# A perceiver layer on one core: first expert's weights and a part of the scatter moved into the routing, the next tile's turn moved two blocks on

## The chip, the cores and the metric

The kernel runs on one core of one Trainium2 chip. The metric is the device time of one execution in microseconds (us). Several executions are timed; the profile shows one of them.

## What is computed

One layer on 32 sequences of 32 tokens of 512 numbers (1,024 tokens), all in float32: a cross attention, a gated delta rule over the tokens of each sequence, and a mixture of experts, each on the layer norm of x and each added to x. The change lies almost wholly in the last part:

```python
x = x + xattn(layernorm(x), ctx, mask)          # 16 heads, 257 context rows
x = x + delta_rule(layernorm(x))                # 16 heads, two states, 32 steps
# mixture of experts, 8 experts, F = 1408, the best 2 for each token
probs = softmax(layernorm(x) @ router_w)
w, idx = top_k(probs, 2); w = w / sum(w)
gate, up = xn @ gate_proj[e], xn @ up_proj[e]   # for each chosen expert e
x = x + sum_e w_e * ((silu(gate) * up) @ down_proj[e])
```

## The kernel before

**Stages.** A stage is a block in which each engine (PE, ACT, DVE, POOL, SP) has its own list of instructions, tied by semaphores. A block ends with a barrier: each engine drains, and none goes on before all have. In order: layer norm (L105), the queries (L280), attend (L355), second norm (L170), then project, recurrence and outputs of the delta rule, a third layer norm (L105 again), `route` (L1327) and `experts` (L1463). `attend` alone takes its semaphores from `cleared_semaphores` (L53), which at its end clears them on POOL, gives them back (L62), and adds one more barrier (L63).

**Routing.** `route` finds each token's two experts and numbers the token-expert pairs so that each expert's pairs fill tiles of 128 rows; there are 23 tiles (`TILES`), the last of them partly empty. The result is `slot` (the row of each pair; the DVE line L1414 writes it), `hot` (a 0/1 matrix that picks the rows of the first tile, L1416 and L1419) and `tile_expert` (each tile's expert, and whether it differs from the tile before). SP loads only the router's matrix here, POOL only writes constants.

**Experts.** POOL scatters the normed tokens to a scratch tensor in memory, `x_slots`, with 16 indirect DMAs (L1646; 128 rows each), one per rank and group of 128 tokens. SP loads each tile's 128 rows back (`xs`, L1471), and where the expert changes its weights, in three groups of up to 512 columns (L1478 gate and up, L1485 down; the load is issued with the condition `fresh`). The load of tile s+1 begins when the last `down` of tile s-1 is done. Tile 0 is the exception: PE gets its rows with 64 matmuls against `hot` (`pick_first`, L1511), and SP reads its expert from `tile_expert` and loads the weights first; the rows of tile 1 come after them.

A tile has six blocks (`NB`) of 256 columns of F, the last of 128; n counts the blocks of all tiles. Products are taken in three matmuls of parts (hi and lo of each operand). For block n:

- ACT copies the weights to `gh` (L1609, three blocks ahead), DVE makes `gl` as the rest (L1674, two blocks ahead). `gh` and `gl` have four buffers.
- PE does gate_up(n) (L1541 to L1543, 12 matmuls), then down(n-2) (L1564), then turn_h(n-1) (L1551, transposes).
- ACT does `silu` (L1622) and DVE multiplies by up (`hid`, L1707); ACT copies the turned `hid` to `hT` (L1633).
- In the third block of a tile (n % NB == 2) PE turns the next tile's rows behind turn_h (`turn_x`, L1528, four transposes), ACT takes them as `xh` (L1591) and DVE the rest as `xl` (L1665). The next tile's first gate_up waits for `xl`.
- When a tile's last down is done, in the second block of the next, ACT copies `y` out (L1597) and stores it.

At the end POOL gathers each token's rows from the stored `y` (L1657), DVE adds them to x (L1694) and adds the last tile's part from PE (L1721).

Each engine follows its own list in order, so an instruction that waits holds all behind it on that engine. The order in which ACT and DVE start the first tile stands here:

```python
split_gate_up(0)      # ACT: gh(0)          # DVE: split_gate_up(0), split_x(0),
take_x(0)             # ACT: xh of tile 0   #      split_gate_up(1), and then per block
split_gate_up(1)                            #      hid(n), split_gate_up(n + 2)
split_gate_up(2)
```

Of the kernel before, what the change touches and what calls it, by code (L numbers as in the profile page):

```python
# [19 lines left out]
P = 128  # L20
# [1282 lines left out]
def route(nc, d, ps, xnT, weight, slot, slot_f, slot_w, tile_expert, column, hot):  # L1303


    with ExitStack() as ctx:
# [17 lines left out]
        counted, ranked, numbered = sem("counted"), sem("ranked"), sem("numbered")  # L1324
        wide = lambda ap: ap[:, :, None].to_broadcast([P, NT, E])
        N_CONSTS = 4 + E + NT + (E - 1) + TILES
        with nc.Block() as block:  # L1327
            @block.sync
            def _(sp):
                sp.dma_start(router[:, :, :], d["router_w"].rearrange("(k p) e -> p k e", p=P)).then_inc(w_in, 16)  # L1330

            @block.gpsimd
            def _(pool):
                nc.gpsimd.memset(ones_m[:, :], 1.0).then_inc(consts, 1)
                nc.gpsimd.memset(lower8[:, :, :], 0.0).then_inc(consts, 1)
                pool.wait_ge(consts, 2)
# [33 lines left out]
            def _(dve):  # L1370
# [35 lines left out]
                link(red(tiles[:, :], over[:, :, :], AX.X, ALU.add))  # L1406
                link(tt(cube[:, :, :], tiles[:, None, :].to_broadcast([P, E, E]), lower8[:, :, :], ALU.mult))
# [6 lines left out]
                nc.vector.tensor_copy(slot[:, :], slot_f[:, :, :].rearrange("p r t -> p (r t)"))  # L1414
# [16 lines left out]
def experts(nc, d, ps, ident, x_nat, xn3, slot, slot_f, slot_w, tile_expert, column, hot, out):  # L1431
# [4 lines left out]
    with ExitStack() as ctx:  # L1436
        sb = lambda name, shape, dt=F32: ctx.enter_context(nc.sbuf_tensor(name, shape, dt))
        sem = lambda name: ctx.enter_context(nc.semaphore(name))
        w_gu, w_d = sb("w_gu", [P, KC, 2, F]), sb("w_d", [P, FC, C])
# [10 lines left out]
        scattered, place_done, p_turned, p_copied, added, f_done, f_added, own = (  # L1450
            sem("scattered"), sem("place_done"), sem("p_turned"), sem("p_copied"), sem("t_added"), sem("f_done"), sem("f_added"), sem("e_own"))
        x_in, gu_in, d_in = [sem(f"xs_in{i}") for i in range(3)], [sem(f"gu_in{g}") for g in range(3)], [sem(f"d_in{g}") for g in range(3)]
# [6 lines left out]
        STEPS = TILES * NB  # L1459
        width = lambda b: min(BLK, F - b * BLK)  # L1460
        group = lambda g: slice(g * 2 * BLK, min((g + 1) * 2 * BLK, F))

        with nc.Block() as block:  # L1463
            @block.sync
            def _(sp):
                def load_x(s):
                    if s == 1:
                        sp.wait_ge(scattered, 16 * 2 * NT)
                    if s >= 4:
                        sp.wait_ge(x_turned, s - 2)  # L1470
                    sp.dma_start(xs[s % 3][:, :], d["x_slots"][s * P:(s + 1) * P, :]).then_inc(x_in[s % 3], 16)  # L1471

                def load_gate_up(s, e, g):
                    if s:
                        sp.wait_ge(gl_done, (s - 1) * NB + 2 * g + 2)
                    cols = group(g)
                    for n, src in enumerate(("gate_proj", "up_proj")):
                        sp.dma_start(w_gu[:, :, n, cols],  # L1478
                                     d[src][bass.ds(e, 1), :, cols].rearrange("a (k p) f -> p (a k) f", p=P), cond=fresh).then_inc(gu_in[g], 16)

                def load_down(s, e, g):
                    if s:
                        sp.wait_ge(d_done, (s - 1) * NB + 2 * g + 2)
                    rows = group(g)
                    sp.dma_start(w_d[:, rows.start // P:rows.stop // P, :],  # L1485
                                 d["down_proj"][bass.ds(e, 1), rows, :].rearrange("a (c p) n -> p (a c) n", p=P), cond=fresh).then_inc(d_in[g], 16)

                for s in range(TILES):
                    e = sp.value_load(tile_expert[0:1, 0, s:s + 1], min_val=0, max_val=E - 1)
                    fresh = sp.value_load(tile_expert[0:1, 1, s:s + 1], min_val=0, max_val=1)  # L1490
                    if 0 < s < TILES - 1:
                        load_x(s + 1)
                    load_gate_up(s, e, 0)
                    load_gate_up(s, e, 1)
                    load_down(s, e, 0)
                    load_gate_up(s, e, 2)
                    load_down(s, e, 1)
                    load_down(s, e, 2)
                    if s == 0:
                        load_x(1)  # L1500
                for t in range(NT):
                    sp.wait_ge(f_added, t + 1)
                    sp.dma_start(out.rearrange("b n c -> (b n) c")[t * P:(t + 1) * P, :], x_nat[:, t, :]).then_inc(stored, 16)
                sp.wait_ge(stored, 16 * NT)

            @block.tensor
            def _(pe):
# [61 lines left out]
                for n in range(STEPS + 2):  # L1569
# [6 lines left out]
                    if n % NB == 2 and n // NB + 1 < TILES:  # L1576
# [11 lines left out]
            def _(act):  # L1588
# [23 lines left out]
                split_gate_up(0)  # L1612
                take_x(0)
                split_gate_up(1)
                split_gate_up(2)
                for n in range(STEPS + 2):
# [18 lines left out]
                    if n % NB == 2 and n // NB + 1 < TILES:  # L1635
# [7 lines left out]
            def _(pool):  # L1643
                for r in range(2):
                    for t in range(NT):
                        nc.gpsimd.indirect_dma_start(  # L1646
                            out=d["x_slots"], out_offset=bass.IndirectOffsetOnAxis(ap=slot[:, r * NT + t:r * NT + t + 1], axis=0),
                            in_=xn3[:, t, :], in_offset=None).then_inc(scattered, 16)
# [13 lines left out]
            def _(dve):  # L1662
# [35 lines left out]
                split_gate_up(0)  # L1698
                split_x(0)
                split_gate_up(1)  # L1700
                for n in range(STEPS + 1):
# [7 lines left out]
                    if n + 2 < STEPS:  # L1709
                        split_gate_up(n + 2)  # L1710
                    if n % NB == 2 and n // NB + 1 < TILES:
# [12 lines left out]
def perceiver_layer(nc, d, out):  # L1724
    with ExitStack() as ctx:
# [19 lines left out]
        with nc.sbuf_tensor("xn3", [P, NT, C], F32) as xn3, nc.sbuf_tensor("hot", [P, NT, P], F32) as hot:  # L1745
            with nc.sbuf_tensor("xnT3", [P, KC, TOK], F32) as xnT:
                layer_norm(nc, "n3_", x_nat, xnT, ident, ps, xn=xn3)
                route(nc, d, ps, xnT, weight, slot, slot_f, slot_w, tile_expert, column, hot)
            experts(nc, d, ps, ident, x_nat, xn3, slot, slot_f, slot_w, tile_expert, column, hot, out)
# [39 lines left out]
```

## Time and profile before

| what | us |
|---|---|
| median of 3 runs | 1919.16 |
| the runs | 1918.14, 1919.16, 1923.44 |
| the profiled execution, its own time | 1923.16 |
| its span, first to last instruction | 1921.4 |
| the routing's block, first issue on SP to PE's first matmul behind it | 1221.2 to 1253.9 |
| one tile behind the first, from turn to turn (1430.03 to 1456.89) | 26.86 |
| PE busy in the span | 1551.8 (81%) |
| DVE busy | 1198.6 (62%) |
| ACT busy | 711.2 (37%) |
| POOL busy | 94.7 (5%) |

The page shows one execution. Its times count from the first instruction; the time of the execution lies 1.8 us above the span. An engine is busy while it executes; a wait at a semaphore is idle time, and the profile names what ended it (the releaser). PE is TensorE's matmul side and PEld its weight load, DVE VectorE, ACT ScalarE, POOL GpSimd, SP the engine that issues most DMAs. A name with a q (SPq, POOLq) is the engine's sequencer. L1541 is line 1541 of the kernel before.

### The profile page before, as it was taken

To read this page: it belongs to the slowest core of one execution; us is meant where nothing else is said; L and a number is where in the kernel's file an instruction comes from. 1 tells how busy PE (TensorE), PEld (TensorE's weight loads), DVE (VectorE), ACT (ScalarE), POOL (GpSimd) and SP (SyncE) were. 2 spreads that over 40 slices of the span, in tenths; PEclk is the share of its full clock that TensorE was granted. 3 is DMA by queue.
4 is the path that set the end of the run, shared out by engine and by line. 5 is a ranking of instruction groups with operands and counts; after the bars stand their busy time and mean duration, and the time that the engine had idled before them with its cause. 6 is when DMAs were issued, how large, how long until landed. Compare 5 with 4: busy or idle time off the path is not lost. (4 is left out here: it accounts for less than half of the span.)

```text
span 1921.4 us, 22239 instructions
## 1 busy us (share of the span) xinstructions
PE 1551.8 (81%) x7255; PEld 1150.9 (60%) x7255; DVE 1198.6 (62%) x2627; ACT 711.2 (37%) x1361; POOL 94.7 (5%) x261
## 2 busy tenths in 40 slices
PE   7999999999799999229300079569999999999998
PEld 3888888888677777103100078546666666666664
DVE  4366556655422977999999746445565555555555
ACT  2333333333244454201000222134555555555552
POOL 0000000000000000003111200030000000000003
PEclk9999999999799999659755569679999999999999
DMA  3211011100214513540100132074515505235104
GB/s 116 77 34 33 16 33 33 33 16 16 66 52 67 93 61 32 92 154 22 44 0 0 45 87 50 1 279 175 184 58 203 195 19 203 105 121 178 37 17 137
DMA packets 116152, 152.93 MB, mean 80 GB/s; under 512 B 47072, under 2 KB 67936, under 8 KB 116064
## 3 DMA queue, kind: packets, MB, share of 16 engines
q1 hardware_dynamic: 110336, 137.68, 24.1%
q0 software_dynamic: 2560, 8.39, 1.3%
q10 hardware_dynamic: 3168, 5.77, 0.8%
q8 instruction: 45, 0.74, 0.2%
q14 instruction: 43, 0.35, 0.1%
HBM read 250.25 MB, written 31.33 MB: 147 GB/s over the span
## 5 line engine op out<-in xcount | busy, mean ns | idle before, releaser
L1674 DVE TENSOR_TENSOR gl<-w_gu,gh 128x2048 fp32r<-128x2048 f32 x138 | 290.8, 2107 | 16.3 <-ACT gh L1609 16.2
L1609 ACT CAST gh<-w_gu 128x2048 fp32r<-128x2048 f32 x138 | 242.3, 1756 | 60.9 <-DMA w_gu<-in_up_proj 50.9
L1564 PE MATMUL bank<-w_d,hT 128*128 128x512 f32 x506 | 244.0, 601 | 11.7 <-ACT hT L1633 11.7
L1541 PE MATMUL bank<-gh,xh 128*128 128x512 f32 (+1 forms) x552 | 219.4, 397 | 11.6 <-DVE xl L1665 9.8
L1707 DVE TENSOR_TENSOR hid<-silu,bank 128x256 f32<-128x256 f32 x138 | 55.1, 399 | 262.6 <-ACT silu L1622 262.6
L1543 PE MATMUL bank<-gh,xl 128*128 128x512 f32 (+1 forms) x552 | 207.4, 376 | 0.0
L1542 PE MATMUL bank<-gl,xh 128*128 128x512 f32 (+1 forms) x552 | 207.2, 375 | 0.0
L1170 PE MATMUL bank<-o_v,xnT 128*128 128x64 f32 x256 | 36.1, 310 | 178.7 <-DMA o_v<-scratch_v_rows 178.7
L1564 PEld LDWEIGHTS bank<-w_d,hT 128*128 128x128 f32 x506 | 92.1, 190 | 86.1 <-issue 55.8
L1170 PEld LDWEIGHTS bank<-o_v,xnT 128*128 128x128 f32 x256 | 35.8, 227 | 179.5 <-DMA o_v<-scratch_v_rows 179.5
L1622 ACT ACTIVATE silu<-bank 128x256 f32<-128x256 f32 x138 | 50.5, 366 | 212.7 <-PE bank L1543 212.7
L1541 PEld LDWEIGHTS bank<-gh,xh 128*128 128x128 f32 x552 | 105.1, 190 | 33.0 <-DVE xl L1665 10.0
L997 PE MATMUL bank<-w_kg,xnT 128*128 128x512 f32 x128 | 60.8, 619 | 74.7 <-DMA bg_row<-in_bg 74.7
L538 DVE COPY probT<-bank 128x512 f32<-128x512 f32 x64 | 41.2, 683 | 127.3 <-PE bank L420 127.3
L1543 PEld LDWEIGHTS bank<-gh,xl 128*128 128x128 f32 x552 | 104.9, 190 | 19.6
L1542 PEld LDWEIGHTS bank<-gl,xh 128*128 128x128 f32 x552 | 105.4, 191 | 14.7
L1005 ACT ACTIVATE r_root<-r_nm 128x8 f32<-128x8 f32 x32 | 6.7, 208 | 274.6 <-DVE r_nm L1083 274.6
L485 ACT ACTIVATE prob<-bank,neg_max 128x257 f32<-128x257 f32 x128 | 59.0, 474 | 86.0 <-DVE neg_max L520 86.0
L997 PEld LDWEIGHTS bank<-w_kg,xnT 128*128 128x128 f32 x128 | 23.7, 195 | 110.2 <-DMA bg_row<-in_bg 74.9
L1053 DVE TENSOR_TENSOR r_prod<-r_gram,r_pr 128x512 f32<-128x512 f32 (+23 forms) x158 | 83.7, 549 | 0.0
L431 PE MATMUL bank<-probT,xv 128*128 128x128 f32 x512 | 65.7, 283 | 17.8 <-DVE o_masked L540 17.8
L369 PE MATMUL bank<-xa_wkv_hi,ctx_hi 128*128 128x512 f32 x192 | 79.0, 411 | 0.6 <-PEq L280 0.6
(293 smaller groups left out, 3073.1 us busy)
## 6 DMA issues: line engine op xcount, KB each, us to landing
w_gu<-in_gate_proj SPq DMA_DIRECT2D x46, 1024.0 KB
w_gu<-in_up_proj SPq DMA_DIRECT2D x46, 1024.0 KB
w_d<-in_down_proj SPq DMA_DIRECT2D x46, 1024.0 KB
w_gu<-in_gate_proj SPq DMA_DIRECT2D x23, 768.0 KB
w_gu<-in_up_proj SPq DMA_DIRECT2D x23, 768.0 KB
w_d<-in_down_proj SPq DMA_DIRECT2D x23, 768.0 KB
ctx_raw<-in_ctxT SPq DMA_DIRECT2D x32, 385.5 KB, 3.8
scratch_gram<-gram SPq DMA_DIRECT2D x8, 768.0 KB, 3.5
```

The source lines that it names most:

```text
L369: pe.matmul(bank, hi(k), other_hi(k), start=(k == 0), stop=False)
L431: mm = pe.matmul(ps[7][:, cols], val[s][:, m, cols], probT[s][:, m, cols], start=(m == 0), stop=(m == 1))
L485: nc.scalar.activation(prob[s][:, c, :], ps[c][:, 0:M], ACT.Exp, bias=neg_max[s][:, c:c + 1], accum_out=total[s][:, c:c + 1]).then_inc(exp ...
L997: pe.matmul(ps[n % 8], xnT[:, k, t * P:(t + 1) * P], wg[:, k, hf * 512:(hf + 1) * 512], start=(k == 0), stop=False)
L1053: ins = tt(parts[x][:, a], G[:, :, lo:hi, 2, 0:cols], bc(pr[nxt % 2][:, a, :, None, 0:cols], [SG, hi - lo, cols]), ALU.mult)
L1170: mm = pe.matmul(ps[O_BANK + 2 * s + h // 8][:, (h % 8) * DK:(h % 8 + 1) * DK], outw[s][:, h, :], v_row[s][:, h, :], start=True, stop=True)
L1541: pe.matmul(bank, xh[s % 2][:, k, :], hi, start=(k == 0), stop=False)
L1542: pe.matmul(bank, xh[s % 2][:, k, :], lo, start=False, stop=False)
L1543: mm = pe.matmul(bank, xl[s % 2][:, k, :], hi, start=False, stop=(k == KC - 1))
L1564: mm = pe.matmul(bank, hT[n % 2][:, c, :], w_d[:, b * (BLK // P) + c, :], start=(b == 0 and c == 0), stop=(b == NB - 1 and c == cs[-1]))
L1609: nc.scalar.copy(gh[n % RING][:, :, :, 0:bw].rearrange("p k a f -> p (k a) f"), w_gu[:, :, :, b * BLK:b * BLK + bw].rearrange("p k a f -> ...
L1674: nc.vector.tensor_tensor(gl[n % RING][:, :, :, 0:bw].rearrange("p k a f -> p (k a) f"), w_gu[:, :, :, b * BLK:b * BLK + bw].rearrange("p ...
```

## The change

1. Where the first tile's expert came from `tile_expert`, it is now always expert 0: `route` sets the number of expert 0's tiles to at least one, with one more small DVE operation on the way to `slot`.
2. The weights of the first tile (expert 0) are loaded by SP in the routing's block, behind the router's matrix. `w_gu`, `w_d` and their semaphores are made outside for that. In the experts' block SP begins with the rows of tile 1, then goes on with tile 1 as before.
3. POOL issues the first five (`AHEAD`) of the 16 scatters in the routing's block, once `slot` is known (`slots_known`), and the other eleven in the experts' block.
4. ACT and DVE split the first three blocks of weights ahead of the first tile's rows; before, DVE made the third behind the first `hid`.
5. The next tile's rows are turned in the fifth block of a tile (`TURN_AT = 4`) on PE, ACT and DVE.
6. `cross_attention` takes its semaphores from `cleared_semaphores` too, so a clear and a barrier end it.

```diff
@@ cross_attention
-        sem = lambda name: ctx.enter_context(nc.semaphore(name))
+        sem = ctx.enter_context(cleared_semaphores(nc))
...
+AHEAD = 5
+
+def scatter(nc, d, xn3, slot, n):
+    return nc.gpsimd.indirect_dma_start(out=d["x_slots"], out_offset=bass.IndirectOffsetOnAxis(ap=slot[:, n:n + 1], axis=0),
+                                        in_=xn3[:, n % NT, :], in_offset=None)
+
+def load_first_expert(sp, d, w_gu, w_d, gu_in, d_in):
+    groups = weight_groups()
+    for part, g in (("gu", 0), ("gu", 1), ("d", 0), ("gu", 2), ("d", 1), ("d", 2)):
+        cut = groups[g]
+        if part == "gu":
+            for n, src in enumerate(("gate_proj", "up_proj")):
+                sp.dma_start(w_gu[:, :, n, cut], d[src][0:1, :, cut].rearrange("a (k p) f -> p (a k) f", p=P)).then_inc(gu_in[g], 16)
+        else:
+            sp.dma_start(w_d[:, cut.start // P:cut.stop // P, :],
+                         d["down_proj"][0:1, cut, :].rearrange("a (c p) n -> p (a c) n", p=P)).then_inc(d_in[g], 16)
@@ route: SP, POOL, DVE
                 sp.dma_start(router[:, :, :], d["router_w"].rearrange("(k p) e -> p k e", p=P)).then_inc(w_in, 16)
+                load_weights(sp)
...
+                pool.wait_ge(slots_known, 1)
+                for n in range(AHEAD):
+                    scatter(nc, d, xn3, slot, n).then_inc(scattered, 16)
...
                 link(red(tiles[:, :], over[:, :, :], AX.X, ALU.add))
+                link(nc.vector.tensor_scalar(tiles[:, 0:1], tiles[:, 0:1], 1.0, None, ALU.max))
...
-                nc.vector.tensor_copy(slot[:, :], slot_f[:, :, :].rearrange("p r t -> p (r t)"))
+                nc.vector.tensor_copy(slot[:, :], slot_f[:, :, :].rearrange("p r t -> p (r t)")).then_inc(slots_known, 1)
@@ experts: SP
-                for s in range(TILES):
+                load_x(1)
+                for s in range(1, TILES):
...
-                    if 0 < s < TILES - 1:
+                    if s < TILES - 1:
                         load_x(s + 1)
...
-                    if s == 0:
-                        load_x(1)
@@ experts: PE, and the same condition on ACT and DVE
-                    if n % NB == 2 and n // NB + 1 < TILES:
+                    if n % NB == TURN_AT and n // NB + 1 < TILES:
                         turn_x(n // NB + 1)
@@ experts: ACT
-                split_gate_up(0)
+                for n in range(3):
+                    split_gate_up(n)
                 take_x(0)
-                split_gate_up(1)
-                split_gate_up(2)
@@ experts: POOL
-                for r in range(2):
-                    for t in range(NT):
-                        nc.gpsimd.indirect_dma_start(...)
+                for n in range(AHEAD, 2 * NT):
+                    scatter(nc, d, xn3, slot, n).then_inc(scattered, 16)
@@ experts: DVE
-                split_gate_up(0)
+                for n in range(3):
+                    split_gate_up(n)
                 split_x(0)
-                split_gate_up(1)
...
-                    if n + 2 < STEPS:
+                    if 0 < n < STEPS - 2:
                         split_gate_up(n + 2)
```

## Rows read from the trace of the kernel before

**Rows 1.** ACT's timeline, first tile: start, us, line, operation, operands, [idle before <- releaser].

```profile
1267.65 1.90 ACT L1609 CAST gh<-w_gu 128x2048 fp32r<-128x2048 f32 x1 [28.61 <-DMA w_gu<-in_up_proj]
...
1285.79 1.90 ACT L1609 CAST gh<-w_gu 128x2048 fp32r<-128x2048 f32 x1 [3.36 <-DMA w_gu<-in_up_proj]
```

**Rows 2.** SP's timeline: the first issue of expert weights.

```profile
1255.51 0.40 SPq L1478 DMA_DIRECT2D w_gu<-in_gate_proj  x1
```

**Rows 3.** PE's timeline: first pick, gate_up 0 and 3, next tile's gate_up 6.

```profile
1253.88 1.41 PE L1511 MATMUL bank<-hot,xn 128*128 128x128 f32 x5 [8.80 <-PEq L1327]
...
1272.52 0.79 PE L1541 MATMUL bank<-gh,xh 128*128 128x512 f32 x1 [9.85 <-DVE xl L1665]
...
1291.64 0.48 PE L1541 MATMUL bank<-gh,xh 128*128 128x512 f32 x1
...
1304.37 0.48 PE L1541 MATMUL bank<-gh,xh 128*128 128x512 f32 x1
```

**Rows 4.** Busy time by stretch: busy us of each engine (count), PE's granted clock, DMA.

```profile
1272.50:1277.00 4.50, 4.48 (x11) 3.51 (x12) 2.17 (x1) 0.25 (x1) 3.65 (x3) 0.50 1.04 411
```

**Rows 5.** The chain that ended last: start, us, what.

```profile
1283.47 7.72 DMA xs<-scratch_x_slots
```

**Rows 6.** DVE's timeline at the routing's end.

```profile
1247.51 0.17 DVE L1414 CAST slot<-slot_f 128x16 int32<-128x16 f32 x1
1247.59 2.35 DVE L1416 TENSOR_TENSOR hot<-slot_f,column 128x1024 f32<-128x1024 f32 x2
...
1253.12 0.22 DVE L1428 TENSOR_REDUCE slot_w<-picked 128x8 f32<-128x64 f32 x1
```

**Rows 7.** Scatters (min/median/max ns, first and last start); then POOL beside DVE.

```profile
L1646 POOL DMA_INDIRECT scratch_x_slots<-xn,slot x16: 956/960/2727, 1254.6 to 1277.1; - x16
...
1269.58 2.29 DVE L1674 TENSOR_TENSOR gl<-w_gu,gh 128x2048 fp32r<-128x2048 f32 x1 [16.24 <-ACT gh L1609]
...
1269.97 2.73 POOL L1646 DMA_INDIRECT scratch_x_slots<-xn,slot  x1 [0.30 <-issue]
```

**Rows 8.** Timeline of DVE and POOL at the kernel's end (L1657 gathers).

```profile
1896.80 1.53 DVE L1694 SCALAR_TENSOR_TENSOR x_nat<-xn,slot_w,x_nat 128x512 f32<-128x512 f32 x2
...
1897.11 1.25 POOL L1657 DMA_INDIRECT xn<-scratch_y_slots,slot  x1 [0.30 <-issue]
...
1908.06 0.94 POOL L1657 DMA_INDIRECT xn<-scratch_y_slots,slot  x1 [0.30 <-issue]
```

**Rows 9.** Source view of the experts' block: its drain on POOL, ns, first and last start.

```profile
L1463 POOLq DRAIN  x1: 9610/9610/9610, 1903.5 to 1903.5; - x1
```

**Rows 10.** Timeline of PE and DVE in a later tile, third to sixth block.

```profile
1430.03 0.60 PE L1528 MATMUL bank<-ident,xs 128*128 128x128 f32 x4
...
1430.38 0.48 PE L1541 MATMUL bank<-gh,xh 128*128 128x512 f32 x1
...
1431.28 0.69 DVE L1665 TENSOR_TENSOR xl<-bank,xh 128x512 fp32r<-128x512 f32 x1 [0.41 <-ACT xh L1591]
...
1433.21 1.88 PE L1564 MATMUL bank<-w_d,hT 128*128 128x512 f32 x4
...
1435.06 0.48 PE L1541 MATMUL bank<-gh,xh 128*128 128x512 f32 x1
...
1443.11 0.48 PE L1541 MATMUL bank<-gh,xh 128*128 128x512 f32 x1
```

**Rows 11.** Timeline of two waits for new experts' weights, in tiles 1 and 11.

```profile
1326.26 1.90 ACT L1609 CAST gh<-w_gu 128x2048 fp32r<-128x2048 f32 x1 [4.33 <-DMA w_gu<-in_up_proj]
...
1328.48 1.22 PE L1564 MATMUL bank<-w_d,hT 128*128 128x512 f32 x1 [2.31 <-ACT hT L1633]
...
1596.83 1.91 ACT L1609 CAST gh<-w_gu 128x2048 fp32r<-128x2048 f32 x1 [1.78 <-DMA w_gu<-in_up_proj]
```

**Rows 12.** Source view: PE's event at the barrier behind attend and behind the clear.

```profile
L355 PEldq EVENT_SEMAPHORE  x1: 51/51/51, 502.5 to 502.5; - x1
...
L63 PEldq EVENT_SEMAPHORE  x1: 51/51/51, 503.0 to 503.0; - x1
```

More of the change, by code:

```diff
@@ L1300, with weight_groups, route @@
            "x_slots": (TILES * P, C), "y_slots": (TILES * P, C)}
-def route(nc, d, ps, xnT, weight, slot, slot_f, slot_w, tile_expert, column, hot):
+AHEAD = 5
+def scatter(nc, d, xn3, slot, n):
+    return nc.gpsimd.indirect_dma_start(out=d["x_slots"], out_offset=bass.IndirectOffsetOnAxis(ap=slot[:, n:n + 1], axis=0),
+                                        in_=xn3[:, n % NT, :], in_offset=None)
+def weight_groups():
+    return [slice(g * 2 * BLK, min((g + 1) * 2 * BLK, F)) for g in range(-(-F // (2 * BLK)))]
+def load_first_expert(sp, d, w_gu, w_d, gu_in, d_in):
[8 more added lines that the diff above has]
+                         d["down_proj"][0:1, cut, :].rearrange("a (c p) n -> p (a c) n", p=P)).then_inc(d_in[g], 16)
+def route(nc, d, ps, xn3, xnT, weight, slot, slot_f, slot_w, tile_expert, column, hot, scattered, load_weights):
     with ExitStack() as ctx:
@@ L1449, in experts @@
         rel = sb("rel", [P, 2, NT])
-        scattered, place_done, p_turned, p_copied, added, f_done, f_added, own = (
-            sem("scattered"), sem("place_done"), sem("p_turned"), sem("p_copied"), sem("t_added"), sem("f_done"), sem("f_added"), sem("e_own"))
-        x_in, gu_in, d_in = [sem(f"xs_in{i}") for i in range(3)], [sem(f"gu_in{g}") for g in range(3)], [sem(f"d_in{g}") for g in range(3)]
+        place_done, p_turned, p_copied, added, f_done, f_added, own = (
+            sem("place_done"), sem("p_turned"), sem("p_copied"), sem("t_added"), sem("f_done"), sem("f_added"), sem("e_own"))
+        x_in = [sem(f"xs_in{i}") for i in range(3)]
         x_turned, xh_done, xl_done, gu_done, silu_done, hid_done = sem("x_turned"), sem("xh_done"), sem("xl_done"), sem("gu_done"), sem("silu_done"), sem("hid_done")
@@ L1459, in experts @@
         STEPS = TILES * NB
+        TURN_AT = 4
         width = lambda b: min(BLK, F - b * BLK)
-        group = lambda g: slice(g * 2 * BLK, min((g + 1) * 2 * BLK, F))
+        groups = weight_groups()
         with nc.Block() as block:
@@ L1473, in load_gate_up @@
                 def load_gate_up(s, e, g):
-                    if s:
-                        sp.wait_ge(gl_done, (s - 1) * NB + 2 * g + 2)
-                    cols = group(g)
+                    sp.wait_ge(gl_done, (s - 1) * NB + 2 * g + 2)
+                    cols = groups[g]
                     for n, src in enumerate(("gate_proj", "up_proj")):
@@ L1634, in _ @@
                                        ps[H_BANK + m % 2][:, 0:bw]).then_inc(hT_done, 1)
-                    if n % NB == 2 and n // NB + 1 < TILES:
+                    if n % NB == TURN_AT and n // NB + 1 < TILES:
                         take_x(n // NB + 1)
@@ L1708, in _ @@
                                                 ALU.mult).then_inc(hid_done, 1)
-                    if n + 2 < STEPS:
+                    if 0 < n < STEPS - 2:
                         split_gate_up(n + 2)
-                    if n % NB == 2 and n // NB + 1 < TILES:
+                    if n % NB == TURN_AT and n // NB + 1 < TILES:
                         split_x(n // NB + 1)
@@ L1744, in perceiver_layer @@
             delta_rule(nc, d, ps, ident, x_nat, xnT, w_kg, bias, wk_in)
-        with nc.sbuf_tensor("xn3", [P, NT, C], F32) as xn3, nc.sbuf_tensor("hot", [P, NT, P], F32) as hot:
+        with nc.sbuf_tensor("xn3", [P, NT, C], F32) as xn3, nc.sbuf_tensor("hot", [P, NT, P], F32) as hot, \
+                nc.sbuf_tensor("w_gu", [P, KC, 2, F], F32) as w_gu, nc.sbuf_tensor("w_d", [P, FC, C], F32) as w_d:
+            scattered = ctx.enter_context(nc.semaphore("scattered"))
+            gu_in, d_in = ([ctx.enter_context(nc.semaphore(f"{n}_in{g}")) for g in range(len(weight_groups()))] for n in ("gu", "d"))
             with nc.sbuf_tensor("xnT3", [P, KC, TOK], F32) as xnT:
                 layer_norm(nc, "n3_", x_nat, xnT, ident, ps, xn=xn3)
-                route(nc, d, ps, xnT, weight, slot, slot_f, slot_w, tile_expert, column, hot)
-            experts(nc, d, ps, ident, x_nat, xn3, slot, slot_f, slot_w, tile_expert, column, hot, out)
+                route(nc, d, ps, xn3, xnT, weight, slot, slot_f, slot_w, tile_expert, column, hot, scattered,
+                      lambda sp: load_first_expert(sp, d, w_gu, w_d, gu_in, d_in))
+            experts(nc, d, ps, ident, x_nat, xn3, slot, slot_f, slot_w, tile_expert, column, hot, scattered, w_gu, w_d, gu_in, d_in, out)
 def kernel(**inputs):
```

13 lines of the change are left out of this document (4 added, 9 removed).

## Prediction, made before the result was known

> **What bounds the kernel now.** I read the page first: PE is 81% busy, but the 40 slices show two low places, the delta rule and a short hole two thirds of the way through. All edits but one lie in that hole and behind it. Then I read the table of waits over the routing and the first tile, and then each engine's timeline of the same stretch, because the edits change who waits for whom there.
>
> ACT's first cast of expert weights waits 28.61 us for its load, and the cast of the third group's block waits again [rows 1]. SP issues that load at 1255.51, behind the routing [rows 2]. PE does the routing's end and picks the first rows from 1253.88, is then idle 9.85 us, starts the first gate_up at 1272.52, the fourth at 1291.64 and the next tile's first at 1304.37 [rows 3]. So the first tile lasts 50.5 us from PE's start in the stage, where a later tile takes 26.9 (table of times above). The clock row adds that the first 4.5 us of gate_up ran at 0.50, the lower level of 1.2 GHz, after the idle 9.85 us [rows 4]. In the chain the second tile's rows come 7.72 us after their issue, because they queue behind the weights [rows 5]. From then on PE sets the pace.
>
> **Weights in the routing.** From first issue to the last gate/up group it takes 1285.79 − 1255.51 = 30.3 us now [rows 1, 2]. Issued behind the router's small load at about 1221.6 (the routing begins at 1221.2, table of times), it is there by about 1252 at the same rate, with no scatter beside it. The first tile's casts then wait for nothing. The load itself costs nothing on the path: only the router's 16 KB is fetched in the routing, and it is ahead in the queue. If that cover went, each microsecond by which the router came late would count in full.
>
> **Scatter in the routing.** DVE has the slots at 1247.51 + 0.17 = 1247.7 [rows 6]. The added maximum makes it 1247.95 (0.22, like the last of [rows 6], and a short gap). DVE still has the two comparisons (2.35 us) and more until 1253.34 [rows 6], now 1253.6. POOL runs five scatters meanwhile: 0.96 us each [rows 7] plus 0.30 between them [rows 8]. But a scatter that meets a DVE operation with two inputs in SBUF is held. One begun at 1269.97 took 2.73 us and ended 0.83 us after the gl that had begun at 1269.58 for 2.29 us [rows 7]. It can get in between two such operations: a gather of 1.25 us ended at 1898.36, 0.80 after the middle of a DVE pair that ran to 1898.33 [rows 8]. In the routing the first two scatters meet comparisons of 1.2 us each and the addition behind them. I add 1.9 us for that: 1248.0 + 5 × 1.26 + 1.9 = 1256.2. Never held would be 1254.3; held until DVE's last operation, 1253.6 + 0.8 + 4 × 1.26 = 1259.4, which I lower to 1258, as the late DVE operations are only 0.2 us long.
>
> A block ends when every engine has drained. POOL's drain at the kernel's end began at 1903.51 (the source view prints 1903.5) and took 9.61 us [rows 9], so it ended at 1913.1, 4.1 us after its last gather's 1908.06 + 0.94 [rows 8]. This is the hidden price of the move: so far POOL drained right after its constants, and DVE ended the routing. Now POOL does: 1256.2 + 4.1 = 1260.3, plus 0.5 from a drained engine to PE's first matmul (1253.34 to 1253.88 now [rows 3, 6]) = **1260.8, or 6.9 us later than before**. Bounds: 0.9 us without a tail of the drain and unheld; 10 us, if the drain lasts as long as a scatter of this stage takes to land (6.4 us: the last began at 1277.1, and the rows' load was issued at 1283.47 [rows 5, 7]) and 1.3 more. I take 4.1 as the only drain behind indirect transfers in the trace.
>
> Skill check: the Trainium skill ("SBUF — State Buffer", Who interferes with whom) says that DVE with two SBUF inputs and GpSimd exclude one another, and that whoever comes first holds the pair for its whole instruction. Here POOL is indeed held, but gl lasts 2.29 us and the DVE pair 1.53 with a POOL transfer under way [rows 7, 8], so the trace shows no hold of DVE. By the rule it would be rival four below.
>
> **First tile.** From PE's start: pick_first lasts 1272.52 − 9.85 − 1253.88 = 8.8 us [rows 3]. Meanwhile ACT casts three blocks (1.90 each [rows 1]) and DVE subtracts three (2.29 each [rows 7]), done by about 8.8. From a turn's end to xl's end takes 1431.97 − 1430.63 = 1.34 us [rows 10]; gate_up begins at 10.2. Then three gate_up of 2.83 and, between them, one down with its turn of 1.85 and one turn of 0.14 [rows 10] give 10.5 us to the fourth, instead of 19.1. I see no stall in it: gl of the fourth block follows the second silu and is done some 2 us before PE asks. From the fourth gate_up to the next tile took 12.73 [rows 3]; the turn, now inside this stretch, adds 0.35 [rows 10]. Sum 10.2 + 10.5 + 13.1 = 33.8 us instead of 50.5: 16.7 gained, less 6.9 of later start: **−9.8 us**. So gate_up starts only about 1.5 us earlier (1271.0); the gain lies in the three blocks behind it.
>
> The second tile's rows: eleven scatters are left, three of them held by gl. By the durations above the last ends some 20 us after PE's start, lands 2.4 to 5.4 us later and its rows take 3 to 7.7 us, so 25 to 33 us. The turn in the fifth block comes at 10.2 + 10.5 + 4.7 + 4.7 = 30 us. Both upper values were taken with weights in the queue, which is now empty: I take 27, no wait. Had the turn stayed in the third block (20 us), PE would have waited; this is what that edit hides.
>
> **Turn in the fifth block, 22 times.** The four transposes move; PE's work is the same. In [rows 10] the fifth gate_up would start 0.35 earlier, the turn would end at 1439.75, xl at about 1441.5 (ACT's and DVE's orders: cast, hT, xh; hid, gl, xl), and the next tile's gate_up starts at 1443.11: 1.6 us to spare, cost nothing. Where a new expert is loaded, the load is issued at a fixed place of the tile before, and the fourth gate_up now comes 0.35 earlier. ACT's wait of 4.33 us reached PE with 2.31 [rows 11], so a wait above 2.0 counts; one of 1.78 [rows 11] becomes 2.13. With two that count already: **+0.8 us**.
>
> **Cleared semaphores.** A clear and a barrier end cross attention. The same pair behind attend lies between PE's barrier events at 502.5 and 503.0 [rows 12]: **+0.6 us** with rounding, on the path, since all engines wait.
>
> **Sum:** −9.8 + 0.8 + 0.6 = −8.4 us. The profiled execution took 1923.16 (span 1921.4), so 1914.8 for it. It is 4.0 us above the median of 1919.16; the runs lie at 1918 to 1919 or at 1923. The late load in [rows 11] costs 2.31 us idle and some 1.7 at the lower clock behind it, an estimate that would explain the two levels. I put the sum on the median: **1910.8 us**.
>
> **Rivals.**
> 1. POOL's drain does not hold the block (a DMA in flight need not keep an engine from draining; for the other side speaks the only such drain in the trace): the start slips 2.8 instead of 6.9 us, 1906.7.
> 2. The block ends later (10 us) and the clock is down at the first gate_up, as in [rows 4], where 11 matmuls took 4.5 us and would take half, +2.2: 1910.8 + 3.1 + 2.2 = 1916.1. Against the clock part: PE idles only 1.4 us ahead of gate_up, instead of 9.85.
> 3. The second tile's rows are late: 33 against 30 us, 1913.8. For it: SP's load waits for all sixteen scatters.
> 4. POOL holds DVE: each of three gl waits up to 0.96 us, so gl is done at 11.7 instead of 8.8, and xl, behind it in DVE's order, 2.1 us later: 1912.9.
> 5. Slower: xl comes too late in every tile, since in the fifth block ACT and DVE each do a full-width cast and subtraction ahead of it while PE has a half-width block next. 1.6 us are to spare; above them each microsecond costs 22 us. From 0.4 us over it the gain is gone; at 1.0 it is 1932.8. Against it: the spacings in [rows 10].
> 6. The change does not do what it says: if the block ended 17 us later, nothing would be gained; 1920.6. No row gives such a length.
>
> **Chances.** My forecast 0.50 (own range 1907 to 1914.5), rivals 0.12, 0.17, 0.09, 0.05, 0.05, 0.02. The range 1905 to 1917.5 takes in the first four rivals. A change below 0.3% (5.8 us, so above 1913.4) is about what this measurement cannot tell from none. Faster: 0.44 of my own, 0.12 of the first, 0.03, 0.04 and 0.03 of the next three = 0.66. Slower (above 1924.9): 0.06. Same: the rest, 0.28.
>
> **What the profile after would show.** Right: ACT's gh at the stage's start without a wait; five scatters on POOL while DVE makes its comparisons, the first two lengthened; PE's first pick at about 1260.8 with POOL's drain ending last; gate_up at 1271, the fourth at 1281.5, the next tile's at 1294.6; later tiles of 26.9 us. Wrong: PE's pick near 1256 (drain), transposes of xs with a wait for DMA in tile one, or a wait for xl at the start of tiles. The forecast fails most likely in the barrier at the routing's end, whose length rests on one drain.

## The result and the profile after

| | us | ratio to before |
|---|---|---|
| before, median of 6 runs beside it | 1919.12 (1917.75 to 1923.44) | |
| after, median of 6 runs | 1912.65 (1909.19 to 1914.48) | 0.9962 [0.9951, 0.9972] |
| after, 6 further runs, with 11 of before at 1918.15 beside them | 1910.19 (1904.14 to 1912.28) | 0.9946 [0.9931, 0.9961] |
| profiled execution, before and after | 1923.16 and 1914.48 | |

The change is faster by about 0.4% to 0.5%. Both medians lie in the forecast range, 1.9 and 0.6 us from the forecast of 1910.8. The median of all twelve runs is 1911.2.

**The routing's end.** Timelines of DVE and POOL after (start, us, line, operation, operands, idle time ahead and what ended it), answering to [rows 6, 8].

```profile
1247.66 0.17 DVE L1446 CAST slot<-slot_f 128x16 int32<-128x16 f32 x1
1247.74 2.35 DVE L1448 TENSOR_TENSOR hot<-slot_f,column 128x1024 f32<-128x1024 f32 x2
...
1253.31 0.22 DVE L1460 TENSOR_REDUCE slot_w<-picked 128x8 f32<-128x64 f32 x1
1260.18 6.70 DVE L1699 TENSOR_TENSOR gl<-w_gu,gh 128x2048 fp32r<-128x2048 f32 x3 [6.66 <-ACT gh L1638]
...
1278.98 2.28 DVE L1699 TENSOR_TENSOR gl<-w_gu,gh 128x2048 fp32r<-128x2048 f32 x1
```

```profile
1248.13 1.86 POOL L1308 DMA_INDIRECT scratch_x_slots<-xn,slot  x1 [24.71 <-DVE slot L1446]
1250.29 1.90 POOL L1308 DMA_INDIRECT scratch_x_slots<-xn,slot  x1 [0.30 <-issue]
...
1255.03 0.96 POOL L1308 DMA_INDIRECT scratch_x_slots<-xn,slot  x1 [0.30 <-issue]
...
1260.15 0.96 POOL L1308 DMA_INDIRECT scratch_x_slots<-xn,slot  x1 [0.30 <-issue]
...
1265.82 1.90 POOL L1308 DMA_INDIRECT scratch_x_slots<-xn,slot  x1 [0.31 <-issue]
...
1274.35 0.96 POOL L1308 DMA_INDIRECT scratch_x_slots<-xn,slot  x1 [0.30 <-issue]
```

The five early scatters end at 1255.99 (forecast 1256.2). The first two are held to twice their length, beside DVE's two comparisons and the addition behind them (1250.13 to 1251.36); the comparisons take 2.35 us as in [rows 6]. The next fence is the source view of the routing's block (duration in ns, first and last start): the two drains that matter. The line below them, from the scatters' own line, says how long they take to land.

```profile
L1354 POOLq DRAIN  x1: 10117/10117/10117, 1247.9 to 1247.9; - x1
L1354 DVEq DRAIN  x1: 24/24/24, 1253.8 to 1253.8; - x1
...
DMA to landing us min/median/max: 2.7/2.7/3.7
```

POOL's drain ends at 1258.0, 4.2 us behind DVE's. So POOL does end the block. But its tail behind the last scatter is 2.0 us, not the 4.1 of [rows 9]. At the median of 2.7 us the last scatter, begun at 1255.03, is there at 1257.7, so the drain ends about when it lands.

**The first tile.** PE after, answering to [rows 3], and ACT, answering to [rows 1].

```profile
1258.28 9.79 PE L1540 MATMUL bank<-hot,xn 128*128 128x128 f32 x64 [13.23 <-PEq L1354]
1269.47 0.50 PE L1570 MATMUL bank<-gh,xh 128*128 128x512 f32 x1 [1.40 <-DVE xl L1690]
...
1279.88 0.48 PE L1570 MATMUL bank<-gh,xh 128*128 128x512 f32 x1
...
1293.03 0.48 PE L1570 MATMUL bank<-gh,xh 128*128 128x512 f32 x1
```

```profile
1258.25 5.50 ACT L1638 CAST gh<-w_gu 128x2048 fp32r<-128x2048 f32 x3 [19.24 <-PEq L1354]
```

ACT starts with the block and waits for no weight. The second tile's rows are asked for long before PE turns them, here on SP's and PE's timelines. They land 2.7 to 2.9 us after their issue, with no weights in the queue, where [rows 5] has 7.72; so they are there at about 1279.9:

```profile
1277.07 2.15 SPq L1503 DMA_DIRECT2D xs<-scratch_x_slots  x2
```

```profile
1289.31 0.60 PE L1557 MATMUL bank<-ident,xs 128*128 128x128 f32 x4
```

From the pick to the next tile's gate_up takes 34.75 us instead of the 50.49 of [rows 3]. The stretches (busy time and count of each engine, granted clock, DMA) show where the pick's 9.79 us went: its first 5.0 us ran at 0.50. In the profiled execution of before, that part was 2.8 us; the last two lines are the kernel before.

```profile
1258.20:1263.20 5.00, 4.92 (x23) 4.95 (x24) 3.02 (x2) 4.95 (x3) 3.70 (x3) 0.50 0.27 105
1263.40:1268.00 4.60, 4.60 (x42) 4.48 (x41) 3.48 (x2) 0.35 (x1) 3.80 (x2) 1.00 0.29 114
1269.40:1904.00 634.60, 618.62 (x2523) 419.31 (x2523) 358.94 (x330) 338.14 (x459) 23.21 (x21) 1.00 0.35 123
```

```profile
1253.90:1256.70 2.80, 2.80 (x13) 2.80 (x14) 0.00 (x0) 0.00 (x0) 1.80 (x2) 0.50 0.14 48
1256.90:1262.70 5.80, 5.78 (x52) 5.59 (x51) 0.00 (x0) 0.00 (x0) 4.28 (x6) 1.00 0.94 301
```

PE had been idle 13.23 us ahead of the pick, 8.80 before [rows 3]. But the longer idle time is not what makes the pick longer. With no scatter ahead (under Experiments) PE is idle only 8.98 us and the pick takes 10.22:

```profile
1254.56 10.22 PE L1540 MATMUL bank<-hot,xn 128*128 128x128 f32 x64 [8.98 <-PEq L1354]
```

Turn alone, which up to here is the kernel before, has 8.79 us of idle time and a pick of 10.21. The 8.80 us of [rows 3] is the shortest pick of the fourteen profiled executions; the others take 9.59 to 10.22.

In the changed kernel gate_up waits only 1.40 us behind the pick, not 9.85. It runs at full clock from its start, where [rows 4] has 0.50, and the level does not fall again before the tail.

**A tile behind it, and the new experts.** First PE and DVE around the moved turn, answering to [rows 10]; then SP, ACT and PE at a new expert, answering to [rows 11].

```profile
1425.58 0.60 PE L1557 MATMUL bank<-ident,xs 128*128 128x128 f32 x4
...
1429.30 0.48 PE L1570 MATMUL bank<-gh,xh 128*128 128x512 f32 x1
```

```profile
1426.84 0.69 DVE L1690 TENSOR_TENSOR xl<-bank,xh 128x512 fp32r<-128x512 f32 x1
```

```profile
1440.23 0.41 SPq L1509 DMA_DIRECT2D w_gu<-in_gate_proj  x1
```

```profile
1449.59 1.90 ACT L1638 CAST gh<-w_gu 128x2048 fp32r<-128x2048 f32 x1 [3.17 <-DMA w_gu<-in_up_proj]
```

```profile
1451.82 1.98 PE L1593 MATMUL bank<-w_d,hT 128*128 128x512 f32 x4 [1.14 <-ACT hT L1661]
```

`xl` is done at 1427.53, 1.77 us ahead of the gate_up that needs it: no tile waits for it, and tiles without a new expert last 26.87 us. At a new expert ACT waits 3.17 us and PE 1.14. The table of waits (total us, times, longest) sums it up for all seven new experts, in the changed kernel and then in the kernel before.

```profile
ACT gh L1638 <- DMA w_gu<-in_up_proj: 18.6, 7, 3.5
```

```profile
ACT gh L1609 <- DMA w_gu<-in_up_proj: 14.0, 7, 4.3
```

### The profile page after: what moved, and what is told of

It reads as the page before. It is cut to its first block and busy times, and to the rows that moved or that the text cites. A ratio compares the mean times of both kernels' runs of the same rounds, so it can differ in the third digit from the quotient of the medians.

```text
span 1912.4 us, 22235 instructions
## 1 busy us (share of the span) xinstructions
PE 1549.6 (81%) x7255; PEld 1148.7 (60%) x7255; DVE 1198.2 (63%) x2628; ACT 709.9 (37%) x1361; POOL 95.9 (5%) x261
```

## Experiments

Each kernel was timed beside the kernel before; where nothing else is said, the edit is to the changed kernel. To compare traces whatever happened ahead of the experts, I cut each profiled execution at four rows: DVE's cast of `slot`, the first gate_up, ACT's copy of the first tile's `y` and of the last tile's. The times between are in us; "same, again" is the same kernel run anew. The stretches come from one execution each and the medians from all, so that of before, profiled at 1923.16, holds more than its usual last stretch. Ahead of these rows, executions differ as well: in kernels with the same code up to there, the cast of `slot` comes anywhere from 1241.86 us (none, order, early) to 1249.97 (two, order, early). A difference of a few us between medians of 4 to 12 runs can be chance of that part.

| kernel | slot to gate_up | to first y | to last y | median (runs) | ratio to before |
|---|---|---|---|---|---|
| before | 25.01 | 40.32 | 592.92 | 1919.1 | |
| changed | 21.82 | 32.03 | 595.08 | 1912.65 (6) | 0.9962 [0.9951, 0.9972] |
| same, again | 21.83 | 32.03 | 591.40 | 1910.19 (6) | 0.9946 [0.9931, 0.9961] |
| turn back | 21.61 | 32.04 | 589.09 | 1908.49 (6) | 0.9950 [0.9938, 0.9963] |
| same, again | 21.93 | 32.07 | 590.66 | 1909.43 (5) | 0.9957 [0.9944, 0.9969] |
| turn alone | 24.87 | 40.40 | 590.86 | 1919.40 (12) | 1.0006 [0.9995, 1.0017] |
| none ahead | 17.99 | 39.99 | 592.99 | 1913.16 (6) | 0.9964 [0.9951, 0.9977] |
| weights alone | 17.91 | 44.52 | 589.74 | 1916.47 (12) | 0.9984 [0.9972, 0.9996] |
| none, order | 17.75 | 33.20 | 591.64 | 1907.47 (6) | 0.9940 [0.9928, 0.9952] |
| early load | 21.75 | 32.02 | 588.44 | 1905.76 (6) | 0.9924 [0.9911, 0.9937] |
| before, early load | 25.23 | 40.13 | 587.77 | 1916.48 (12) | 0.9983 [0.9972, 0.9994] |
| two, order, early | 18.12 | 32.04 | 588.37 | 1902.30 (5) | 0.9915 [0.9902, 0.9928] |
| none, order, early | 17.67 | 33.10 | 588.41 | 1903.75 (5) | 0.9921 [0.9908, 0.9934] |
| two, order, third | 17.96 | 32.04 | 588.03 | 1898.13 (4) | 0.9889 [0.9875, 0.9903] |

**Turn back.** The turn in the fifth block only in the first tile, in the third after it.

```diff
-if n % NB == TURN_AT and n // NB + 1 < TILES:
+if n % NB == (TURN_AT if n < NB else 2) and n // NB + 1 < TILES:
```

> The changed kernel, but only the first tile turns the next rows in its fifth block; all later tiles turn them in the third again. Theory A (the moved turn makes PE's fourth gate_up 0.36 us earlier against a load issued at a fixed place, so each of seven new experts' loads reaches PE by 0.36 us more): ACT's waits at these loads shorten by about 0.36 us for the same time to land, the tiles with a load lose about 2.5 us less in all, and the time is about 1910.3 us. Theory B (the place of the turn is worth nothing; loads only landed later in the profiled execution by chance): within 0.5 us of the changed kernel's 1912.65. The start of the first tile stays at about 1258.3 and its first gate_up at 1269.5 under both.

Measured 1908.49: 4.2 us below the changed kernel by medians, 2.3 by the ratios. That is more than the 0.8 forecast for the turn, so I asked whether it was the size or chance.

**None ahead.** All scatters back in the experts' block: `AHEAD = 0`.

> The changed kernel with no scatter in the routing (AHEAD = 0); all sixteen in the experts' block. Theory A (POOL's five scatters and its drain set the routing's end): PE's first pick comes at about 1254.1 instead of 1258.3, right behind DVE's last operation, gate_up 4.2 us earlier; the last scatter ends at about 1278, the next tile's rows land at about 1283, and the turn in the fifth block at about 1284.8 does not wait: about 1908.4 us. Theory B (scattering ahead pays: without it the second tile's rows are late): PE waits for xs in the fifth block by 2 us or more, and the time is 1911 us or above.

The block's end came out as the theory has it: DVE ends it, POOL's drain is 34 ns, and gate_up comes 3.8 us sooner behind `slot`. Yet the time is that of the changed kernel, as the other theory has it, though not by the wait that it named: PE waits for no rows. The first tile is 8.0 us longer. Here are POOL's drain (source view), then SP, ACT and PE in the first tile's fifth block:

```profile
L1354 POOLq DRAIN  x1: 34/34/34, 1248.5 to 1248.5; - x1
```

```profile
1284.36 2.15 SPq L1503 DMA_DIRECT2D xs<-scratch_x_slots  x2
1286.82 0.12 SPq L1509 DMA_DIRECT2D w_gu<-in_gate_proj  x1
1287.04 0.08 SPq L1509 DMA_DIRECT2D w_gu<-in_up_proj  x1
```

```profile
1287.12 1.90 ACT L1638 CAST gh<-w_gu 128x2048 fp32r<-128x2048 f32 x1 [7.13 <-DMA w_gu<-in_up_proj]
```

```profile
1289.35 3.78 PE L1593 MATMUL bank<-w_d,hT 128*128 128x512 f32 x4 [5.10 <-ACT hT L1661]
```

ACT waits 7.13 us for weights that are already there: the second tile has the same expert, and its load is skipped by its condition. But the issue itself stands in SP's list behind the load of the second tile's rows, and that one waits for all sixteen scatters. PE stands 5.10 us for it, and from 1287.9 to 1294.5 its clock is granted at 0.50. The prediction had asked only when the rows arrive, not what waits behind their load in SP's list.

**None, order.** None ahead, and the second tile's weights placed ahead of its rows in SP's list.

```diff
+    if s == 1:
+        load_gate_up(s, e, 0)
+        load_x(1)
     if s < TILES - 1:
         load_x(s + 1)
```

> The changed kernel with no scatter ahead (as the run with none ahead) and the second tile's weight issue placed ahead of its load of rows in SyncE's order, and nothing else. Theory (with none ahead the 4 us won at the block's end were given back because the skipped weight issue stood behind the load of rows in SyncE's order): ScalarE no longer waits 7 us for weights at the second tile; what is left is a wait of TensorE for the rows of about 1 to 2 us, and the time is about 3 us under that of the run with none ahead: 1910 us. Rival (the rows themselves are what is late): the wait moves to TensorE's turn whole, 5 us or more, and the time stays at 1913 us.

1907.47, 5.7 us below the run without the reorder, where about 3 were expected. The long wait is gone; what is left is the rows' own lateness, on PE's timeline:

```profile
1285.92 0.66 PE L1560 MATMUL bank<-ident,xs 128*128 128x128 f32 x4 [0.95 <-DMA xs<-scratch_x_slots]
```

So SP's list cost 6.8 us of the first tile (39.99 to 33.20), the rows 1.2.

**Weights alone.** `AHEAD = 0` and `TURN_AT = 2`: of the moves, only the weights stay in the routing.

> Of the change only the first expert's weights in the routing and the earlier split; no scatter in the routing, and the next tile's rows turned in the third block everywhere. Theory A (the turn in the fifth block is needed to hide the rows, the scatter ahead costs more than it gives): PE's first pick at about 1254.1, first gate_up at about 1265, then PE waits some 8 us at the transposes for the second tile's rows, landing at about 1283; fourth gate_up at about 1283.5; about 1911.5 us. Theory B (the rows come early enough even for the third block): no wait there, below 1906 us.

PE waits 10.38 us at the turn in the third block:

```profile
1285.67 1.11 PE L1557 MATMUL bank<-ident,xs 128*128 128x128 f32 x4 [10.38 <-DMA xs<-scratch_x_slots]
```

The wait was expected at 8 and the time at 1911.5; the first tile lost 12.5 us against the changed kernel's and the median is 1916.47. With no scatter ahead, then, the turn in the fifth block is what lets the first tile keep its gain. Whether it is needed with five ahead is not shown: the rows land at about 1279.9 there, and a turn in the third block would stand just ahead of the fourth gate_up, at 1279.88, so it would hardly have waited. No run has five ahead and the first tile's turn in the third block.

**Early load.** The next tile's first group of gate and up weights one place earlier in SP's list.

```diff
     load_down(s, e, fresh, 1)
+    if s < TILES - 1:
+        e2, fresh2 = expert_of(s + 1)
+        load_gate_up(s + 1, e2, fresh2, 0)
     load_down(s, e, fresh, 2)
```

> The changed kernel, with the next tile's first group of gate and up weights issued on SP ahead of the tile's last load of down weights, some 8 us earlier. Theory A (the load of a new expert, issued too late, is what the later tiles lose): ACT waits for no weights at a new expert, all tiles take 26.9 us, six to seven us less than in the profiled execution of the changed kernel and about 4.5 us less in the median, 1908 us, with a spread of runs below 2 us. Theory B (the loss lies elsewhere, or the wait moves on to the second group): 1912 us, the wait found at another line.

1905.76. SP and ACT at the first new expert; this issue at 1295.21 was at 1303.62 in the changed kernel:

```profile
1295.21 0.39 SPq L1509 DMA_DIRECT2D w_gu<-in_gate_proj  x1
```

```profile
1310.47 1.89 ACT L1647 CAST gh<-w_gu 128x2048 fp32r<-128x2048 f32 x1
```

No wait for weights is left at any new expert, and first to last `y` takes 588.44 us. In the two executions of the changed kernel that stretch took 591.40 and 595.08, so of their waits about 3.0 and 6.6 us were on the path. The expected spread below 2 us did not come: the runs lie from 1900.63 to 1908.13, so the late weights are not what spreads them.

**Before, early load.** The same edit on the kernel before.

> The kernel before, with the first group of the next expert's gate and up weights issued one place earlier in SyncE's order, ahead of the last group of the down weights. It is the control for the same edit made on the changed kernel. Theory A (the late weights cost about 5.5 us in the kernel before, of which 1.3 us lie at the second tile, whose weights wait for nothing but their own transfer): no wait of ScalarE for weights at any new expert, and 3 to 5 us faster than before, about 1915 us. Rival (the early order only helps where the turn is in the fifth block): within 1 us of before.

1916.48, 2.3 us under before by the medians and 3.3 by the ratios (1.2 to 5.4): the waits are gone as well, and the 3 to 5 us expected are neither confirmed nor excluded. The profiled execution of before, which has the tile of [rows 11] at 31.1 us, is 5.2 us longer from first to last `y`.

**Turn alone.** The kernel before with only the turn moved.

> The kernel before, with nothing but the turn of the next tile's rows moved from the third block to the fifth in every tile but the first. Theory A (the moved turn is what costs at a new expert: the sequencer's order of TensorE leaves 0.4 us less between the issue of a new expert's weights and their use, and the weights land late anyway): slower than before by 2.5 to 4 us, so about 1922 us, and ScalarE's waits for the new gate and up weights grow from 14.0 us in the kernel before to about 18 us. Rival (the gain from turning back was an accident of when the transfers fell, coming from the earlier start): no change, within 1 us of before.

No difference is shown: 1919.40, between a gain of 1 and a loss of 3.3 us. ACT's waits for new weights come to 14.4 us, where the theory that the moved turn costs 2.5 us or more asked for about 18 instead of 14.0. That speaks against it, though its 2.5 us still lie in the interval. So I ran the pair of the changed kernel and the turn back a second time:

> The changed kernel itself once more, beside the kernel with the turn back in the third block, to size what the moved turn costs. The prediction put it at 0.8 us over seven new experts; the first run with the turn back was 4.2 us better by medians and 2.3 us by ratios, and the turn moved alone in the kernel before cost 1.2 us with an interval from a gain of 1 to a loss of 3.3 us. Theory A (the turn costs 3 us or more): this run is 3 us or more above its neighbour, at about 1912 us. Rival (it costs about 1 us; the changed kernel's first profile had fallen on late landings, 9.15 us after issue in the mean against 8.5 to 8.7 in the others): 0.5 to 2 us above its neighbour, 1910 to 1911 us.

> The changed kernel with the turn back in the third block in all tiles but the first, a second time, for the size of the moved turn. Theory A: 3 us or more below the changed kernel of the same call, about 1908.5 us, and in the trace the landing of new weights after their issue is about 8.5 us in the mean against over 9 in the changed kernel. Rival: 0.5 to 2 us below it, with the landings alike in both.

0.8 us apart by the medians, and by the ratios the other way round. All runs together: 1911.2 for the changed kernel (12), 1909.4 with the turn back (11). From issue to ACT's cast the weights took 8.55 us in the mean of the seven new experts here and 8.86 with the turn back, so late landings don't belong to the fifth block; the changed kernel's first profile, with 9.15, had caught late ones. The moved turn's cost is not resolved: the two pairs put it between a gain of 2.1 us (ratios, second pair) and a loss of 4.2 (medians, first pair). The 1.8 us between the pooled medians lies inside that.

**Two, order, early.** Two scatters ahead, the early load, and the second tile's weights ahead of its rows.

> The changed kernel with the early load, two scatters ahead instead of five, and the second tile's weight issue placed ahead of its load of rows in SyncE's order. Theory: the routing then ends with VectorE (about 1254.5 us instead of 1258.3), nothing queues behind the scatters on SyncE, and about 3.5 us are won over the early load alone: about 1902 us. Rival (the scatters left over are held by VectorE's copies as they are with none ahead, and the rows of the second tile come late): the second tile's turn waits and the gain over the early load alone is under 1 us, about 1905 us.

1902.30, as expected. POOL's two scatters in the routing, the drains (source view), and PE:

```profile
1250.44 1.86 POOL L1308 DMA_INDIRECT scratch_x_slots<-xn,slot  x1 [24.73 <-DVE slot L1446]
1252.61 1.90 POOL L1308 DMA_INDIRECT scratch_x_slots<-xn,slot  x1 [0.30 <-issue]
```

```profile
L1354 POOLq DRAIN  x1: 6195/6195/6195, 1250.2 to 1250.2; - x1
L1354 DVEq DRAIN  x1: 24/24/24, 1256.0 to 1256.0; - x1
```

```profile
1256.66 10.02 PE L1547 MATMUL bank<-hot,xn 128*128 128x128 f32 x64 [9.30 <-PEq L1354]
```

The last scatter's operation ends at 1254.51 and POOL's drain at 1256.4, a tail of 1.9 us, and DVE's at 1256.0: nearly level. From `slot` to gate_up it takes 3.7 us less than with five ahead (21.8 to 18.1), and the first tile is as short as there (32.04). So, with the second tile's weights ahead of its rows, three of the five early scatters buy nothing but a later block end.

**None, order, early.** The same with none ahead.

> The run with two scatters ahead, the early load and the second tile's weights ahead of its rows, with none ahead instead of two. Theory (two scatters ahead cost the routing nothing, since it ends with VectorE in both cases, and with none ahead the sixteen scatters end about 5 us later and TensorE waits for the second tile's rows): 2 to 3 us slower than with two ahead, 1904.5 us, with a wait of TensorE for the rows at the second tile. Rival (the rows come in time with none ahead as well): the same as with two, 1902.3 us.

1903.75: slower by 1.2 to 1.5 us, about half of what was expected and inside the intervals of both runs. In the trace it is 1.1 us of the first tile, with a wait of 0.8 for the rows, less 0.45 from the block.

**Two, order, third.** Two ahead, order, early load, and the turn back in the third block.

> The run with two scatters ahead, the early load and the second tile's weights ahead of its rows, with the turn back in the third block in all tiles but the first. Theory (the turn's place costs only through late weights, and with the early load nothing waits for weights): the same time within 1 us, 1902.3 us, all steady tiles 26.9 us. Rival (the place of the turn has a price of its own in the order of TensorE): 2 us or more to either side.

1898.13, the best of all, 1.1% under before. From `slot` to the last `y` it takes 638.0 us against 638.5 of the same kernel with the turn in the fifth block, which is the expected tie. The median is 4.2 us lower all the same, but over 4 and 5 runs that were not made side by side. Whatever the rest is, it is not in the experts' part of these traces. The part ahead of `slot`, which differs by up to 8.1 us between executions, is wide enough for it; that it is chance is not shown, and it stays open.

## Why the prediction was right, and where its terms were off

1. **Weights in the routing: right.** ACT's 28.61 and 3.36 us of [rows 1] are gone and nothing on the path took their place.
2. **POOL ends the block: right; the term for its tail was mis-sized.** The scatters ended 0.2 us from the forecast, but the drain's tail was 2.0 us (1.9 with two ahead) instead of 4.1. The 4.1 came from gathers at the kernel's end, the only drain to be seen, and those take longer to land (3.5 to 4.6 us from their start, the scatters here 2.7). PE's pick began at 1258.28 instead of 1260.8, 4.4 us later than before where the sum had 6.9. Rival one, no tail at all and 2.8 us, falls as well: POOL's drain ends 2.0 us behind its last scatter, and with none ahead the block ends with DVE.
3. **pick_first: mis-sized, 8.8 against 9.79 us.** It was read from one execution, whose pick is the shortest of all fourteen. That the change lengthened it is not shown: in the two other profiles of the code before it takes 10.21 and 9.71 us. What sets how long the lower level lasts under the pick stays open; the length of the idle time ahead of it does not. Rival two falls: the block ended earlier than forecast, and gate_up ran at full clock.
4. **The first tile: right in its structure.** Fourth gate_up 10.41 us behind the first (forecast 10.5), the next tile's 13.15 later (13.1), turn and `xl` without a wait. From `slot` to the first `y` the gain is 11.5 us where the sum has 9.8; the two terms above, +2.5 and −1.0, make up nearly all of it.
5. **Clears and the added operation: the clear as forecast, nearly.** PE's events of the second pair of barriers stand at 514.2 and 514.9, so 0.7 us where 0.6 was forecast. The price of both on the whole time is not resolved, as the part ahead of `slot` differs by up to 8.1 us between executions.
6. **The turn: nothing in steady tiles, as forecast; its price at the new experts is not resolved.** `xl` has 1.77 us to spare (forecast 1.6), so rival five falls; 0.8 us was forecast at the new experts. The loss to late weights as a whole was taken as unchanged beyond that. By the medians the early load saves 2.3 us in the kernel before (1918.8 to 1916.5) and 5.4 in the changed one (1911.2 to 1905.8); by the ratios it is 3.3 and 4.2 to 7.3. A greater loss in the changed kernel would explain in part why 11.5 us at the start became about 8 at the end, but neither that nor that it comes from the turn is shown.
7. **The start profile against the median.** That one late load explains the two levels of before's runs was wrong. The 51 further runs of before fill the range from 1913.64 to 1924.43 without two levels, and without any wait for weights runs still spread over 4.7 us (1901.71 to 1906.44).

So the structure of the forecast held, but that the number came within 0.4 us of the median of twelve runs is partly luck: the tail was 2.1 us too long, the pick 1.0 too short, and some 3 to 4 us of the start's gain do not show at the end.

Rival four, by which POOL holds DVE, did not come either. A scatter began at 1260.15 and ended at 1261.11; DVE's three `gl` began at 1260.18 and took 6.70 us, 2.23 each, against 2.28 for one without a scatter beside it (1278.98). POOL's scatters beside `gl` went from 0.96 to 1.90. Only POOL paid, and in the other runs with scatters beside three `gl` these took 6.69 or 6.70 us as well. The Trainium skill ("SBUF — State Buffer", Who interferes with whom) calls the pair of ports that DVE and GpSimd share an exclusive lock, and says that the order of issue decides who blocks. By that the scatter, which was first, would have held `gl` until 1261.11; the trace does not agree.

Rival three did not happen in the changed kernel: SP issued the rows 12 us ahead of the turn (1277.07 and 1289.31). They landed about 21.6 us after PE's start, where the forecast had 25 to 33 and took 27. The estimate was too long, and on it rested the reason given for the moved turn, that in the third block PE would have waited. With none ahead the rows were late indeed: a wait of 0.95 us once the weights stood ahead of them in SP's list, and 10.38 with the turn in the third block. The wait in SP's list itself no rival named.

## What to carry to other kernels

Work moved ahead of a barrier has a price in that barrier: put there only as many asynchronous transfers as land before the slowest engine is done (here two, not five). A load that is skipped still has its place in its queue's list, so ask of every wait in that list what unrelated signal stands behind it. And before pricing an edit by one profiled execution, see which of its waits are chance: here the late weights and the length of the first pick varied from one execution to the next, and one load moved in SP's list removed the waits for weights.

## What the runs showed of the hardware

- A drain of POOL behind five indirect scatters ended at 1258.0, about when the last one landed (1255.03 + 2.7). Its tails were 2.0 us, and 1.9 behind two scatters, against 4.1 behind gathers, which land 3.5 to 4.6 us after their start [rows 8, 9], and 34 ns with none in flight.
- The first group of a new expert's gate and up weights (2 MB in two loads) reached ACT 7.84 to 11.27 us after its first issue, in kernels of before and after alike.
- The granted clock stayed at 1.00 for 634 us in the changed kernel, through single waits of PE of up to 1.4 us; with none ahead a wait of 5.10 us ended inside a stretch of 6.6 us at 0.50.
- Behind the same idle time of 8.79 to 8.80 us, PE's 64 matmuls of the first pick took 8.80, 9.71 and 10.21 us in three executions (before; before, early load; turn alone). The granted clock was 0.50 for the first 2.8 us in the shortest, and for 4.9 or more in the other two.
